# Convolution and channel-mix stages: additions by accumulating transfers, another order on three engines, no clearing products

### What does this kernel compute?

```python
# first layer, 8 sequences of 1024 tokens, 256 channels
up = u @ in_w + in_b                       # 768 channels
uc = conv3(up, short_w) + short_b          # three taps along the tokens
x0, x1, v = split(uc)
vx = v * x1
y  = irfft(rfft(vx, 2L) * rfft(k, 2L))     # long convolution, k from a small MLP
yv = (y + vx * filt_bias) * x0
out = yv @ out_w + out_b

x = x + layernorm(first(layernorm(x)))     # the residual additions
x = x + layernorm(second(layernorm(x)))    # second layer: channel mix, W_r, W_k, W_v
```

### What was edited?

The first of the two sums on each `pm` buffer is no longer an instruction of GpSimd: GpSimd issues a transfer from one half of the buffer to the other that adds as it writes (512 KB), after a one-element product of its own (`tick`). The second sum, `yf`, stays on GpSimd, after both transfers of a part are issued. The residuals of both layers are added in the same way, straight from DRAM (1024 KB and 512 KB), so the loads of residuals and their buffers go. The products of zeros go: the first real product into a bank opens it. On TensorE, ScalarE and VectorE the order of a step changes.

```diff
 # second layer
-            pool.wait_ge(res_loaded[par], 16 * (p + 1))
-            pool.tensor_tensor(z[par][:, :, :], z[par][:, :, :], x_res[par][:, :, :], ALU.add).then_inc(added, 1)
+            pool.dma_start(z[par][:, :, :], tokens(x_dram, 2 * p + par), accum_op=ALU.add).then_inc(added[par], 16)
 # first layer, GpSimd
                 for n in range(2):
+                    m = pm[2 * (k % 2) + n]
                     c = 8 * i + 2 * k + n
+                    wait(pool, ticked, c)
+                    pool.wait_ge(mul, c + 1)
+                    pool.tensor_tensor(tick[:, :], consts["eps"][:, 0:1], consts["eps"][:, 0:1], ALU.mult).then_inc(ticked, 1)
+                    pool.dma_start(m[:, 0, :, :, :], m[:, 1, :, :, :], accum_op=ALU.add).then_inc(comb[n], 16)
+                for n in range(2):
                     m = pm[2 * (k % 2) + n]
-                    pool.wait_ge(mul, c + 1)
-                    pool.tensor_tensor(m[:, :, :, 0, :], m[:, :, :, 0, :], m[:, :, :, 1, :],
-                                       ALU.add).then_inc(comb, 1)
-                    pool.wait_ge(comb, c + 1)
+                    pool.wait_ge(comb[n], 16 * (4 * i + k + 1))
                     if n == 0:
                         wait(pool, i_mm, 4 * i + k - 1)
-                    pool.tensor_tensor(yf[k % 2][:, :, n, :], m[:, :, 0, 0, :], m[:, :, 1, 0, :],
+                    pool.tensor_tensor(yf[k % 2][:, :, n, :], m[:, 0, :, 0, :], m[:, 0, :, 1, :],
                                        ALU.add if n else ALU.subtract).then_inc(half, 1)
...
-            pool.wait_ge(res_loaded[par], 16 * (p + 1))
-            pool.tensor_tensor(z, z, residual[par], ALU.add).then_inc(added, 1)
+            pool.dma_start(z, src, accum_op=ALU.add).then_inc(added, 16)
 # first layer, ScalarE
-            do(1, take(0))
-            do(1, take(1))
             do(1, keep_up(0))
...
             do(1, keep_up(5))
+            do(1, first_tap(5))
+            do(1, keep_vt((0, 1)))
             do(0, keep_anti)
-            do(1, keep_vt((0, 1)))
             do(1, keep_vt((2, 3)))
-            do(1, first_tap(5))
+            do(2, take(0))
+            do(2, take(1))
 # first layer, VectorE
             do(1, fold_vx(1))
+            do(1, conv(4))
+            do(1, conv(5))
             do(0, unfold)
             do(0, times_x0)
-            do(1, conv(4))
-            do(1, conv(5))
 # first layer, TensorE
-                        if k == 0:
-                            pe.matmul(pG[h][:, r, :, :].rearrange("p x t -> p (x t)"), zeros[:, 0:P],
-                                      zeros[:, P:P + BLK], start=True, stop=False)
                         for n in range(2):
                             mm = pe.matmul(pG[h][:, r, folded(k, n), :], yf[k % 2][:, r, n, h * P:(h + 1) * P],
-                                           back_grid[:, n, k, :], start=False,
-                                           stop=k == KT - 1 and n == 1)
+                                           back_grid[:, n, k, :], start=k == 0 and n == 0,
+                                           stop=k == KT - 1 and n == 1, skip_group_check=True)
...
-            do(1, turn(1))
             do(-1, project_out)
-            do(1, project(0))
             do(0, forward(1))
+            do(1, project(0))
...
+            do(1, turn_vx((0, 1)))
             do(0, inverse(3))
-            do(1, turn_vx((0, 1)))
             do(1, turn_vx((2, 3)))
+            do(2, turn(0))
             do(1, forward(0))
-            do(2, turn(0))
+            do(2, turn(1))
```

More of the change, by code:

```diff
@@ L353, in channel_mix @@
     back = TokenNorm(ph, "back")
-    x_res, z, r = ([ph.sb(f"{n}{b}", [P, TT, D]) for b in range(2)] for n in ("x_res", "z", "r"))
+    z, r = ([ph.sb(f"{n}{b}", [P, TT, D]) for b in range(2)] for n in ("z", "r"))
+    late.at += 2 * TT * D * 4
     middle = late.at
@@ L363, in channel_mix @@
     x_loaded = [ph.sem(f"x_loaded{b}") for b in range(2)]
-    res_loaded = [ph.sem(f"res_loaded{b}") for b in range(2)]
     stored = [ph.sem(f"stored{b}") for b in range(2)]
@@ L377, in channel_mix @@
     z_done = ph.sem("z")
-    added = ph.sem("added")
+    added = [ph.sem(f"added{b}") for b in range(2)]
     w_loaded = ph.sem("w_loaded")
@@ L395, in load @@
             sp.dma_start(x[par][:, :, :], tokens(x_dram, 2 * p + par)).then_inc(x_loaded[par], 16)
-        def load_res(p, par):
-            wait(sp, added, 2 * p + par - 1)
-            sp.dma_start(x_res[par][:, :, :], tokens(x_dram, 2 * p + par)).then_inc(res_loaded[par], 16)
         def store(p, par):
-            sp.wait_ge(added, 2 * p + par + 1)
+            sp.wait_ge(added[par], 16 * (p + 1))
             sp.dma_start(tokens(y_dram, 2 * p + par), z[par][:, :, :]).then_inc(stored[par], 16)
         def body(do):
-            do(-1, load_res)
             do(4, load)
@@ L2263, in hyena @@
     vT = ph.sb("vT", [P, KT, 2, D])
-    zeros = ph.sb("zeros", [1, P + BLK], F32R)
+    room.at += 2560
     front = TokenNorm(ph, "front", 2 * TT)
+    tick = ph.sb("tick", [P, 1])
     spectra_at = room.at
@@ L2272, in hyena @@
     z = zy[:, :].rearrange("p (t d) -> p t d", d=D)
-    residual = [t[:, :, :].rearrange("p a (b d) -> p (a b) d", d=D) for t in x0]
     pE = [ph.ps(f"pE{n}", [P, BLK]) for n in range(2)]
@@ L2289, in hyena @@
     mul = ph.sem("mul")
-    comb = ph.sem("comb")
+    comb = [ph.sem(f"comb{n}") for n in range(2)]
+    ticked = ph.sem("ticked")
     half = ph.sem("half")
@@ L2316, in sync @@
     def sync(sp):
[L2317 to L2322, removed]
         def load(p, par):
@@ L2333, in store @@
             i = 2 * p + par
-            sp.wait_ge(added, i + 1)
+            sp.wait_ge(added, 16 * (i + 1))
             dst = y_dram[bass.ds(i * SEQ, SEQ), :].rearrange("(t p) d -> p t d", p=P)
@@ L2338, in body @@
         def body(do):
-            do(-1, load_residual)
             do(2, load)
@@ L2359, in sync @@
         steps.rest(2)
-        load_residual(*LAST)
         yield
@@ L2383, in add @@
         def add(p, par):
-            pool.wait_ge(back.done, 2 * p + par + 1)
-            pool.wait_ge(res_loaded[par], 16 * (p + 1))
-            pool.tensor_tensor(z, z, residual[par], ALU.add).then_inc(added, 1)
+            i = 2 * p + par
+            pool.wait_ge(back.done, i + 1)
+            src = x_dram[bass.ds(i * SEQ, SEQ), :].rearrange("(t p) d -> p t d", p=P)
+            pool.dma_start(z, src, accum_op=ALU.add).then_inc(added, 16)
         def body(do):
@@ L2513, in scalar @@
             next(filt)
+        take(0)(0, 1)
+        take(1)(0, 1)
         steps = Steps(act, BATCH, AHEAD, BEHIND, body)
@@ L2535, in stage @@
                     wait(dve, fold_done, 4 * i)
-                if kind == "x0":
-                    wait(dve, added, i - 1)
                 dve.wait_ge(t0_done, 6 * i + n + 1)
@@ L2563, in stage @@
                         k_all = ks[:, k, part, :, :].rearrange("p (o s) d -> p o s d", o=2)
-                        last = dve.tensor_tensor(pm[2 * (k % 2) + n][:, :, part, :, :], src, k_all, ALU.mult)
+                        to = pm[2 * (k % 2) + n][:, :, :, part, :].rearrange("p s o d -> p o s d")
+                        last = dve.tensor_tensor(to, src, k_all, ALU.mult)
                     last.then_inc(mul, 1)
@@ L2624, in body @@
             do(1, fold_vx(1))
+            do(1, conv(4))
+            do(1, conv(5))
             do(0, unfold)
             do(0, times_x0)
-            do(1, conv(4))
-            do(1, conv(5))
-        dve.memset(zeros[:, :].bitcast(F32), 0.0)
         dve.memset(up[0][:, 0:2], 0.0)
@@ L2633, in vector @@
         filt = lf["vector"](dve)
-        dve.wait_ge(in_loaded, IN_COUNT)
         front_stats(0, 0)
@@ L2637, in vector @@
         next(filt)
+        dve.wait_ge(in_loaded, IN_COUNT)
         conv(0)(0, 0)
@@ L2759, in body @@
         def body(do):
-            do(1, turn(1))
             do(-1, project_out)
+            do(0, forward(1))
             do(1, project(0))
-            do(0, forward(1))
             do(1, project(1))
@@ L2796, in tensor @@
         next(filt)
+        turn(0)(0, 1)
         forward(0)(0, 0)
-        turn(0)(0, 1)
+        turn(1)(0, 1)
         pe.wait_ge(padded, 1)
```

### What does the profiler show before the change?

How to read it: one execution, slowest core, us unless ns; L and a number is a source line. 1 busy time by engine, 2 the same in 40 slices (tenths; PEclk the granted TensorE clock), 3 DMA queues, 4 the chain that set the end, 5 groups by cost and what they waited for, 6 DMA issues and landing times.

```text
span 2997.4 us, 43098 instructions
## 1 busy us (share of the span) xinstructions
PE 2795.7 (93%) x16148; PEld 2136.1 (71%) x16148; DVE 1787.1 (60%) x3383; ACT 1432.9 (48%) x2352; POOL 806.4 (27%) x613
## 2 busy tenths in 40 slices
PE   5898888886998999989999999999999999999997
PEld 2455555554776788777878787878777777778897
DVE  6698898865775666664444444443535353556665
ACT  3433333313654443435555655554555456545554
POOL 0355565564882112210110101010102010111112
PEclk8999999988998999999999999999999999999999
DMA  2001111012442111102010104341324133578641
GB/s 87 15 29 43 43 42 42 28 36 91 147 150 70 37 42 42 42 29 92 7 51 15 43 23 153 121 147 43 134 92 173 52 120 121 160 236 257 210 120 57
DMA packets 167084, 257.81 MB, mean 86 GB/s; under 512 B 12083, under 2 KB 135941, under 8 KB 157712
## 3 DMA queue, kind: packets, MB, share of 16 engines
q1 hardware_dynamic: 166928, 255.73, 25.9%
HBM read 188.59 MB, written 67.11 MB: 85 GB/s over the span
## 4 chain that ended last, share of the span: by engine, by line
PE 78%; DVE 11%; ACT 4%; issue 4%; POOL 2%; DMA 1%; SPq 0%; DVEq 0%; POOLq 0%; ACTq 0%
PE t_pg L98 8%; PE t_pg L99 8%; PE t_pg L100 8%; PE t_pH L98 4%; PE t_pH L100 4%; PE t_pH L99 4%; PE t_pH L1243 4%; PE t_pH L1245 4%; PE t_pH L1244 4%; PE hy_pF L2718 3%; DVE hy_pm L2564 3%; PE la_pA L98 2%; PE la_pS L1054 2%; PE la_pA L100 2%; PE la_pA L99 2%
## 5 line engine op out<-in xcount | busy, mean ns | idle before, releaser
L1220 DVE TENSOR_TENSOR t_gp_lo<-t_gp_lo_whole,t_gp_hi 128x512 fp32r<-128x512 f32 x512 | 415.1, 813 | 717.2 <-ACT t_gp_hi L1215 714.4
L1210 ACT ACTIVATE t_gp_lo_whole<-t_pg,t_b 128x512 f32<-128x512 f32 x384 | 262.4, 683 | 411.0 <-PE t_pg L100 405.8
L98 PE MATMUL t_pg<-t_hp_hi,t_w_lo 128*128 128x512 f32 x1024 | 408.2, 399 | 0.0
L99 PE MATMUL t_pg<-t_hp_lo,t_w_hi 128*128 128x512 f32 x1024 | 405.0, 395 | 0.0
L100 PE MATMUL t_pg<-t_hp_hi,t_w_hi 128*128 128x512 f32 x1024 | 404.7, 395 | 0.0
L1215 ACT ACTIVATE t_gp_hi<-t_gp_lo_whole 128x512 fp32r<-128x512 f32 x512 | 323.9, 633 | 16.2
L1243 PE MATMUL t_pH<-t_w_hi,t_gp_lo 128*128 128x256 f32 x1024 | 290.5, 284 | 0.0
L1245 PE MATMUL t_pH<-t_w_hi,t_gp_hi 128*128 128x256 f32 x1024 | 287.2, 280 | 0.0
L1244 PE MATMUL t_pH<-t_w_lo,t_gp_hi 128*128 128x256 f32 x1024 | 287.1, 280 | 0.0
L98 PEld LDWEIGHTS t_pg<-t_hp_hi,t_w_lo 128*128 128x128 f32 x1024 | 193.9, 189 | 48.1 <-ACT t_gp_lo_whole L1210 9.2
L100 PEld LDWEIGHTS t_pg<-t_hp_hi,t_w_hi 128*128 128x128 f32 x1024 | 194.1, 190 | 44.7
(11 more groups left out here) (257 smaller groups left out, 5492.6 us busy)
## 6 DMA issues: line engine op xcount, KB each, us to landing
t_tw<-expert_rows_dram SPq DMA_DIRECT2D x64, 1024.0 KB, 7.3
t_xres<-x_after SPq DMA_DIRECT2D x32, 512.0 KB, 5.4
t_base<-base_rows_dram SPq DMA_DIRECT2D x64, 256.0 KB, 7.7
batch_weights<-t_mw SPq DMA_DIRECT2D x64, 256.0 KB, 2.3
t_raw<-batch_weights SPq DMA_DIRECT2D x128, 128.0 KB, 6.1
hy_x<-u_dram SPq DMA_DIRECT2D x16, 512.0 KB, 3.9
hy_x<-u_dram SPq DMA_DIRECT2D x8, 1024.0 KB, 5.9
x_after<-hy_zy SPq DMA_DIRECT2D x8, 1024.0 KB, 4.5
```

Of the source, the lines that this page charges most:

```text
L98: pe.matmul(out, w_lo, x_hi, start=start, stop=False)
L99: pe.matmul(out, w_hi, x_lo, start=False, stop=False)
L1210: act.activation(self.g[s], self.pg[s][:, :], ACT.Gelu_apprx_tanh, bias=bias).then_inc(self.g_done, 1)
L1220: dve.tensor_tensor(self.gp[s][1][:, :], self.g[s], self.gp[s][0][:, :].bitcast(F32), ALU.subtract).then_inc(self.lo_done, 1)
```

### How fast was the old version?

| what | where | value |
|---|---|---|
| PE, DVE, ACT, POOL busy | whole span | 93%, 60%, 48%, 27% |
| PE, DVE, POOL busy | 350 to 400 us (first layer) | 43.07, 47.94, 35.03 of 50 us |
| PE busy, granted clock | 750 to 800 us (second layer) | 50.00 of 50 us, 1.00 |
| `hy_acc` L2540, DVE, 128x1024 | 100 to 500 us; one instance at 278.21 us | mean 1763 ns; 1.28 us |
| `hy_vx` L2544, DVE, 128x1024 | 100 to 500 us; one instance at 279.53 us | mean 2268 ns; 1.28 us |
| `hy_vx` L2548, DVE, 128x1024 | 100 to 500 us; one instance at 239.25 us | mean 2240 ns; 1.23 us |
| `hy_fold` L2577, DVE, 128x512 | 100 to 500 us; a pair at 240.51 us | mean 1494 ns; 1.29 us for two |
| `hy_yf` L2379, POOL, 128x512 | 100 to 500 us | mean 1609 ns |
| `hy_pG` L2737 (zeros), PE | 100 to 500 us, 4 per sequence | mean 491 ns |
| PE waits for `hy_pE` (L2704) on ACT L2430 | 100 to 450 us | 19.8 us, longest 6.1 us |

### Did it help?

The kernel now needs 2.4% less time.

The kernel takes 2925.32 us (median of four; 2923.49 to 2927.19) against 2996.72 us before (2995.68 to 2997.77): 71.4 us less, a ratio of 0.9762, 95% interval 0.9745 to 0.9779. The profiled execution has a span of 2923.5 us (before 2997.4).

What follows compares the result with a forecast made beforehand. VectorE, busy nearly throughout the first layer and stretched by GpSimd's additions, was taken as the bound. About 9 us off six and a half sequences (58 us), less 10, plus 5, gave 53 us: 2943 us, range 2890 to 2988 us.

Steps and rivals of the forecast that it cites:

- What bounds the kernel: First layer: VectorE is busy for nearly all of a 75.5 us sequence, much of it stretching beside GpSimd's additions.
- Some 9 us of VectorE's time, which is on the path: First layer, per sequence: two thirds of VectorE's stretching should go with the additions taken off GpSimd, some 9 us.
- some 14 us of stretching: First layer, per sequence: VectorE's taps, products with x1 and folds lose about 14 us beside GpSimd's additions.
- The 3.38 us: First layer: one VectorE form takes 3.38 us while GpSimd adds beside it, 1.31 us when it doesn't.
- The new order lets the last taps cover the wait for the last inverse: First layer, the changed order: the last taps cover the wait for the last inverse; no size given.
- Most is hidden: Transfer latency: 10 us of other work hides most; only the last sequence exposes some 3 us for each of four parts.
- the 5 to 8 us estimated: First sums: an accumulating 512 KB transfer was estimated to take 5 to 8 us, against 2.6 us of addition.
- Less 10 us at the drain: Last sequence, four parts in a row: exposed transfer latency takes 10 us off the gain.
- The second layer gains little; 5 us from it and the start: Second layer gains little because TensorE is full there; it and the start together give 5 us.
- 5 and 58: Gains claimed: 5 us from the start and second layer, 58 us from six and a half sequences at about 9 us.
- The rival: Accumulating transfers, 10 us or more each in series, fill 95 us per sequence: about 3110 us; chance of slower 0.15.

### Why was the prediction right, and where its sum was off?

**The main cause.** Half of the gain of 71.4 us (35.7 us) comes only when two edits stand together: the first sums as transfers, and the new order. With the old order, handing the first sums to transfers saves 4.9 us (2972.96 to 2968.1; single runs of the two overlap); with the sums on GpSimd, the new order saves 7.0 us (2972.96 to 2965.92); both save 47.6 us (to 2925.32). The transfers shorten VectorE's work, and the order keeps VectorE busy while they are under way. With the old order they cut VectorE's busy time from 63.7 to 56.6 us per sequence, but its idle time rises from 7.3 to 12.9 us; with the new order the busy time falls from 63.9 to 58.1 us and the idle time from 6.1 to 4.8 us. The other 23 us or so come with the residuals by transfer and the missing zero products (2995.93 us before in that comparison, 2972.96 us with them alone): VectorE's busy time falls by 4.1 us per sequence there (67.8 to 63.7) and the sequence by 4.2 us (75.2 to 71.0). The zero products, put back into the changed kernel, cost 5.8 us, so the residuals account for about 17 us if the two add up; no run has the residuals alone.

**What bounds the kernel: right.** VectorE was said to be nearly full in the first layer, and much of its time to be stretching beside GpSimd's additions. Its busy time per sequence fell from 67.8 to 58.1 us for the same work. With the first sums put back on GpSimd it is 63.9 us. The stretching is a wait and not a slower pace. In the kernel before, a 128x1024 instruction of VectorE beside the addition of the residual ended 1.08 us after it:

```profile
232.65 5.49 POOL L2386 TENSOR_TENSOR hy_zy<-hy_zy,hy_x 128x2048 f32<-128x2048 f32 x1
233.81 5.41 DVE L2544 SCALAR_TENSOR_TENSOR hy_acc<-hy_up,hy_sw,hy_acc 128x1024 f32<-128x1024 f32 x1
```

An instruction of the same size beside a sum of 2.36 us (284.90 to 287.26 us) ended at 288.34 us, again 1.08 us after; alone it takes 1.28 us. The Trainium skill, page "SBUF — State Buffer", section "SBUF: two separate sides", says that VectorE and GpSimd share a pair of ports under an exclusive lock that is held for the whole instruction; by these numbers the trace agrees, to the 0.2 us by which 1.08 us is short of 1.28 us.

**"Some 9 us of VectorE's time, which is on the path": right in size, 9.7 us, but short for the sequence.** That two thirds of some 14 us of stretching would go (the terms given add up to 14.6) was an estimate without a row behind it. The 3.38 us in it is a mean of instances beside the addition of the residual (5.41 us) and beside a second sum (2.17 us); of the 9.7 us, 4.1 went with the residual by transfer and the rest with the first sums. The sequence lost 12.3 us (75.2 to 62.9). The other 2.6 us is waiting of VectorE that went as well: over four sequences its wait for the forward products fell from 9.7 to 5.6 us, and that for ScalarE's copy of the last inverse from 6.5 to 1.7 us. With the old order put back alone the first of these is 9.5 us again, so it goes with the order. The prediction put no price on it. TensorE's waits fell too: before, it stood idle some 6 us per sequence for VectorE and ScalarE ahead of the turns of vx (the transposes of the folded product vx), and its granted clock averaged 0.94 of full speed; after one such pause of 6.07 us and another of 0.69 us, eight products of `forward` took 5.60 us at a granted clock of 0.66, against 3.60 us at the full 2.4 GHz. After the change that wait is 1.4 us in four sequences and the clock is 1.00. What the clock alone is worth no run shows; with the old order put back it is 0.99 and the sequence still takes 69.5 us.

**"The new order lets the last taps cover the wait for the last inverse": right, and far too small.** It stood beside the sum as a help without a number. It is a condition: with the old order put back alone VectorE waits 32.5 us in four sequences for ScalarE's copy of the last inverse, a sequence takes 69.5 us, and 42.8 us of the gain are gone. With the new order, the same wait is 1.7 us. That the moved taps do it, rather than the moves on the other two engines, isn't shown by a run.

**"Most is hidden" of the transfers' latency, for other work stands between the products: right only in the new order.** With the old order it is exposed at the end of each sequence, as just said, and not in the last alone. A 512 KB transfer that adds lands in 4.8 us, just under the 5 to 8 us estimated. In the new order, leaving the first sums out altogether saves 16.2 us more, 2.0 us per sequence and a few at the end, against 8 x 2.64 = 21.1 us of GpSimd's time per sequence that went with the additions.

**"Less 10 us at the drain", for latency exposed in the last sequence: wrong.** The seventh projection out starts 74.9 us earlier than before (624.60 to 549.75 in TensorE's timelines), the eighth 75.0 us (678.30 to 603.33), so the drain lost nothing on balance. The latency does show there: from the seventh projection to the eighth the changed kernel takes 53.6 us, and 46.8 us without the first sums. But the additions cost nearly as much: with the first sums back on GpSimd the same step takes 51.7 us, and in the kernel before it took 53.7 us. So against the additions the transfers cost 1.9 us in this step, where 10 us were charged. The two transfers of a part are under way together and the two additions follow one another, which would explain it; no run isolates it.

**"The second layer gains little; 5 us from it and the start": right.** The first projection out starts 6.5 us earlier, 173.91 against 180.37, and the last `cm_pV` product, the second layer's last, 74.6 us earlier, 823.2 against 897.8: the second layer added nothing to the 75.0 us it got. Why the start gained 6.5 us the runs don't show.

Where the prediction summed 53 us, the profiled executions thus show 6.5 us at the start and 68.4 us in six sequences of the steady state, where 5 and 58 were said, and 0 instead of -10 at the drain; the later layers gave 1 us back (span 73.9 us shorter; the medians differ by 71.4 us). The bound on VectorE was understood; that the transfers pay only with the new order was not, and no term of the sum hung on it. The rival, transfers that set the pace at 10 us or more each, fell with the 4.8 us: all queues together were busy for 56% of the time.

### What carries over to other kernels?

When an addition on GpSimd stretches VectorE, an addition by transfer can cost less although it lands later than the addition would be done, provided that the engine it frees has other work at that point: move the transfer and its cover together, since here each without the other was worth 5 to 7 us and both 48 us. Count what an engine does per period apart from what it waits: the busy time showed at once which of the two an edit had changed. An edit that is tried alone and brings little need not be dropped before its partner is tried.

### What did the runs show of the hardware?

A transfer that adds landed later than the nearest plain one in the record: a median of 4.8 us for 512 KB from SBUF to SBUF, against 3.9 us for a load of that size from DRAM in the kernel before. It was slowest where other transfers ran beside it. The source line of the transfers in the kernel after:

```profile
L2359 POOL DMA_DIRECT2D hy_pm<-hy_pm x64: 858/894/1210, 115.4 to 586.2; - x64
...
DMA to landing us min/median/max: 4.4/4.8/8.4
```

Two of the slowest (median 8.3 us) are those of 304 to 314 us, where a store of 1024 KB and two loads of 512 KB had been issued just before and the DMA share was 1.01. The 512 KB loads beside them became slower as well, 5.7 us against 3.9 us. A residual of 1024 KB takes 9.6 us to be added from DRAM, a plain load of the same size took 5.9 us. The Trainium skill, page "DMA: Bandwidth & Descriptors", section "Anatomy of one DMA — SWDGE (gpsimd) path", gives 2.0 us plus bytes over 436,000 per microsecond for a transfer that GpSimd issues, which makes an estimated 3.2 us for 512 KB; the 4.4 us of the fastest are above that, and the measurement decides. The issue itself took 0.86 to 1.21 us of GpSimd's time, not a negligible share of the 2.64 us that the addition took.
